# Causal score tiles of at most 256 keys or queries in single PSUM banks, one transfer per shift, and a new order of the steps

**Profiler page.** One profiled execution on the slowest core, in us unless ns is written; L12 is line 12 of the kernel. 1 busy time (PEld: TensorE's weight loads), 2 busy tenths in 40 slices (PEclk: granted clock), 3 DMA queues, 4 the chain that ended last, 5 costly groups with the idle time before them and its releaser, 6 DMA issues. The chain is left out here.

```text
span 552.7 us, 11806 instructions
## 1 busy us (share of the span) xinstructions
PE 450.6 (82%) x4195; PEld 284.4 (51%) x4195; DVE 377.2 (68%) x938; ACT 301.9 (55%) x818; POOL 175.6 (32%) x335
## 2 busy tenths in 40 slices
PE   1677776887788778998899887989998798988893
PEld 0334444544456555765456544545556436567761
DVE  5499999999988885436276769552824617684354
ACT  1488977887879997124672141456471354501152
POOL 3078877888876888010000000000000000130000
PEclk9999999999988999999999989899999888999997
DMA  7920000000001000042207740000013210001311
GB/s 270 283 82 2 1 2 2 2 1 2 2 3 19 10 1 3 7 79 49 41 4 127 143 75 2 2 3 2 15 38 58 58 37 12 7 14 58 87 31 38
DMA packets 25149, 23.12 MB, mean 42 GB/s; under 512 B 9586, under 2 KB 24018, under 8 KB 24658
## 3 DMA queue, kind: packets, MB, share of 16 engines
q1 hardware_dynamic: 25092, 22.38, 17.2%
HBM read 17.33 MB, written 4.81 MB: 40 GB/s over the span
## 5 line engine op out<-in xcount | busy, mean ns | idle before, releaser
L1658 POOL TENSOR_SCALAR SCRATCH<-EB,RW 128x512 f16<-128x512 f32 (+1 forms) x224 | 123.5, 551 | 18.7 <-PE PAIR L987 0.8
L1521 ACT ACTIVATE EB<-PAIR,NM 128x512 f32<-128x512 f32 (+1 forms) x256 | 126.4, 509 | 3.2 <-POOL SCRATCH L1658 0.5
L1617 POOL TENSOR_TENSOR RS<-VE,HALF 128x4 f32<-128x4 f32 x16 | 17.5, 1096 | 308.9 <-DVE VE L1196 186.2
L1279 DVE TENSOR_REDUCE MX<-PAIR 128x2 f32<-128x1024 f32 x64 | 77.6, 1214 | 2.3 <-PE PAIR L966 1.8
L909 PE MATMUL PAIR<-MASK,IDB 128*128 128x256 bf16 x542 | 71.6, 278 | 0.0
L1410 DVE TENSOR_REDUCE NM<-PAIR 128x2 f32<-128x1024 f32 (+3 forms) x64 | 48.9, 819 | 27.4 <-PE PAIR L1089 27.3
L1112 PE MATMUL PAIR<-BIG,KS 98*77 98x512 bf16 (+4 forms) x208 | 56.5, 353 | 11.4 <-DMA BIG<-MT 5.1
L987 PE MATMUL PAIR<-IDH,SCRATCH 128*128 128x128 f16 (+1 forms) x640 | 50.9, 224 | 16.6 <-POOL SCRATCH L1658 16.5
L909 PEld LDWEIGHTS PAIR<-MASK,IDB 128*128 128x128 bf16 x542 | 51.8, 99 | 12.2 <-issue 4.0
L1314 DVE TENSOR_SCALAR SCRATCH<-PAIR 128x1024 bf16<-128x1024 f16 (+1 forms) x80 | 53.6, 675 | 4.7 <-PE PAIR L987 4.5
L1084 PE MATMUL PAIR<-KS,BIG 96*128 96x77 bf16 (+4 forms) x448 | 46.2, 234 | 11.0 <-DVE NM L1410 4.9
(11 more groups left out here) (111 smaller groups left out, 743.1 us busy)
## 6 DMA issues: line engine op xcount, KB each, us to landing
V<-in_v_c SPq DMA_DIRECT2D x1, 2048.0 KB
KS<-in_zeros_c SPq DMA_DIRECT2D x1, 1536.0 KB
q_parts_l<-PARTS SPq DMA_DIRECT2D x12, 128.0 KB
BIG<-q_parts_l SPq DMA_DIRECT2D x4, 384.0 KB
W<-in_weights SPq DMA_DIRECT2D x1, 1216.0 KB, 8.0
Rrows<-in_rows SPq DMA_DIRECT2D x1, 1024.0 KB, 5.9
BIG<-q_parts_l SPq DMA_DIRECT2D x4, 256.0 KB
BIG<-MT SPq DMA_DIRECT2D x56, 4.0 KB
```

Source lines behind the costliest of these rows:

```text
L1279: ins = dve.tensor_reduce(MX[:, g % NR, 0:2], banks[:, :, :], AX_X, ALU.max)
L1521: ins = act.activation(E[:, r, bank, at:at + L.keys], banks[:, bank, at:at + L.keys], ACT.Exp, bias=NM0[:, r, i:i + 1], scale=Scalar.scale ...
L1658: ins = pool.tensor_scalar(PQ[:, r, bank, at:at + L.keys], E[:, r, bank, at:at + L.keys], RW[:, r, i:i + 1], ROUND_HALF, ALU.mult, ALU.add)
```

**Timings so far.**

| | before |
|---|---|
| time, median of three runs | 552.5 us |
| the profiled execution, and its span | 554.5 us, 552.7 us |
| TensorE busy (share of the span) | 450.6 us (82%) |
| VectorE busy | 377.2 us (68%) |
| ScalarE busy | 301.9 us (55%) |
| GpSimd busy | 175.6 us (32%) |
| mean granted TensorE clock | 0.967 |

**Task.**

```python
x = L0(x, ctx)   # a1: self-attention, a2: attention to ctx (both 8-bit quantised, 16 heads), gated MLP
x = L1(x, ctx)   # l1: attention to the 77 rows of ctx, 16 heads, layer norm
x = L2(x, ctx)   # sa: causal self-attention, 16 heads; ca: attention to ctx; MLP; three layer norms
x = L3(x, ctx)   # l3: attention to ctx, 8 heads, with a causal mask; layer norm

# the causal self-attention of L2, where most of the change acts
scores = jnp.einsum('bqhd,bkhd->bhqk', q, k)            # 512 x 512 for each of 16 heads
scores = scores - jnp.triu(jnp.full((Sk, Sk), 1e10), k=1)
att = jax.nn.softmax(scores / sqrt(128), axis=-1)
out = jnp.einsum('bhqk,bkhd->bqhd', att, v)
```

**Modification.** Four things change. In the causal self-attention, `rows` with 128 columns takes one bank for all four heads of a group (one step and one maximum for four heads where there were two of two), `rows` with 256 columns takes one bank for two heads; `tile` with 256 queries takes one bank for two heads, and with 128 queries one bank for four heads (one exponential where there were two). These, `shift_turn` and `return` may now lie in H0, H1 or MB. `shift_stack` is one DMA transfer of both parts instead of two. In the plan the costs and the landing times differ: the three stacking transfers of a split no longer follow one another and land after 2.5, or 4, 5 and 6 us, `shift_stack` costs 0.65 instead of 1.28 us, and rows wait for all three runs. The table BONUS is replaced whole, so the order of the steps changes everywhere, in the quantised part too.

```diff
+for L_ in FLOAT_LAYERS:
+    L_.row_steps = ([(0, 0)] if L_.self_attention else []) + [(c, p) for c in range(L_.self_attention, L_.chunks)
+                                                             for p in range(2)]
+    L_.tile_steps = [(k, p) for k in range(L_.key_tiles) for p in range(2) if (k, p) != (3, 1)]
...
 BONUS = {
-    ('', 'a1', 0): -50, ('', 'a1_o', 0): 24, ('', 'a1_o', 1): -4, ('', 'a2', 0): -890, ('', 'a2', 1): -213,
...
+    ('', 'a1', 0): 15, ('', 'a1', 1): 12, ('', 'a1_o', 0): -72, ('', 'a1_o', 1): -23, ('', 'a2', 0): -161,
...
-    PLACES = {"MB": ("MB",), "PV": ("PV",), "half": ("H0", "H1"), "scores": ("P0", "P1"), "pair": ("P0", "P1", "H")}
+    PLACES = {"MB": ("MB",), "PV": ("PV",), "half": ("H0", "H1"), "scores": ("P0", "P1"), "pair": ("P0", "P1", "H"), "bank": ("H0", "H1", "MB")}
...
-            self.step("SP", ("part",) + key + (part,), b, 0.58, [(source,) + key, ("part",) + key + (part - 1,) if part else None], landing=1.80)
+            self.step("SP", ("part",) + key + (part,), b, 0.58, [(source,) + key], landing=1.80)
         for part in range(3):
             self.step("SP", ("stack",) + key + (part,), b, 0.38,
-                      [("part",) + key + (part,)] + after + ([("stack",) + key + (part - 1,)] if part else []),
-                      landing=3.0 if n < P else 5.5)
+                      [("part",) + key + (part,)] + after, landing=2.5 if n < P else 4.0 + part)
...
+        for c, p in L.row_steps:
+            heads = 4 if sa and c == 0 else 2
+            self.step("PE", ("rows",) + e + (c, p), b,
+                      (0.107 * c + 0.225) * heads / 2 if sa else 0.38 if L.causal else 0.30,
+                      [("stack", w, L.name, b, run) for w in "qk" for run in range(3)] + [older and ("shift",) + older],
+                      take="bank" if sa and c < 2 else "pair")
...
-        self.step("SP", ("shift_stack",) + e, b, 1.28, [("shift_take",) + e], landing=2.0)
+        self.step("SP", ("shift_stack",) + e, b, 0.65, [("shift_take",) + e], landing=2.0)
...
+            self.step("PE", ("tile",) + e + (k, p), b, heads * (n + (P if L.causal else 0)) / 2380, after,
+                      take="bank" if sa and k >= 2 else "pair")
+            self.step("ACT", ("tile_exp",) + e + (k, p), b, 0.10 + 0.00082 * n * heads, [("tile",) + e + (k, p)],
+                      give=("tile",) + e + (k, p), table="exp")
...
                 sp.wait_ge(*shift_taken.at((name, b, i)))
-                for part in range(SHIFT_PARTS):
-                    r = SHIFT_ROW + part
-                    sp.dma_start(QS[r:r + 1, b, GROUP * i:GROUP * (i + 1), :],
-                                 MT[part * GROUP:(part + 1) * GROUP, b, i % 2, :]).then_inc(
-                        *shift_stacked[b][i % 2].tick((name, i), 16))
+                sp.dma_start(QS[SHIFT_ROW:SHIFT_ROW + SHIFT_PARTS, b, GROUP * i:GROUP * (i + 1), :],
+                             MT[0:SHIFT_PARTS * GROUP, b, i % 2, :]).then_inc(
+                    *shift_stacked[b][i % 2].tick((name, i), 16))
...
+                for m in range(GROUP if (c, p) == (0, 0) and L.self_attention else 2):
...
+                        if L.self_attention and c < 2:
+                            out = half_of(key)[:, m * n:(m + 1) * n]
+                        else:
+                            out = pair_of(key)[:, m, lo:lo + n]
...
+                if L.self_attention and c == 0:
+                    ins = dve.tensor_reduce(NM[:, b, i % 2, :, 0], half_of(key).rearrange("p (j c) -> p j c", j=GROUP),
+                                            AX_X, ALU.max, negate=True)
...
+                if k == 3:
+                    src = half_of(key).rearrange("p (r m c) -> p r m c", r=2, m=2)
+                    at = L.places(i, k, 0)
+                    dst = EB[b].rearrange("p (r x) -> p r x", r=2)[:, :, at:at + 2 * P].rearrange(
+                        "p r (m c) -> p r m c", m=2)
...
+                act.activation(dst, src, ACT.Exp, scale=L.scale).then_inc(*tile_exp_ready.tick((name, b, i, k, p)))
```

More of the change, by code:

```diff
@@ L148 @@
 BONUS = {
[7 rows of a table removed]
-    ('', 'sa', 1): 26, ('', 'sa_o', 0): -5, ('', 'sa_o', 1): 53, ('', 'sa_x', 0): -3, ('', 'sa_x', 1): 30,
[72 rows of a table removed]
-    ('take', 'a2_o', 1): -99, ('take', 'ca_o', 0): -14, ('take', 'ca_o', 1): 82, ('take', 'ca_x', 0): -107,
-    ('take', 'ca_x', 1): 506, ('take', 'ff2_x', 1): 49, ('take', 'l1_o', 0): -3, ('take', 'l1_o', 1): 50,
-    ('take', 'l1_x', 0): 36, ('take', 'l1_x', 1): 135, ('take', 'l3_x', 0): 39, ('take', 'l3_x', 1): -47,
-    ('take', 'ln1', 0): 75, ('take', 'ln1', 1): 61, ('take', 'ln2', 1): 48, ('take', 'ln3', 0): -24,
@@ L233 @@
-    ('take', 'ln3', 1): 10, ('take', 'sa_o', 0): -114, ('take', 'sa_x', 0): -58, ('tile', 'ca', 0): -13,
[4 rows of a table removed]
-    ('turn', 'ca_o', 0): -123, ('turn', 'ca_o', 1): -2, ('turn', 'ca_x', 0): -38, ('turn', 'ca_x', 1): 115,
-    ('turn', 'l1_o', 0): 81, ('turn', 'l1_o', 1): -24, ('turn', 'l1_x', 0): -17, ('turn', 'l1_x', 1): 52,
-    ('turn', 'l3_x', 1): -57, ('turn', 'ln1', 0): 41, ('turn', 'ln1', 1): 4, ('turn', 'ln2', 0): 8,
-    ('turn', 'ln2', 1): -116, ('turn', 'ln3', 0): 12, ('turn', 'ln3', 1): 267, ('turn', 'sa_o', 0): -104,
@@ L242 @@
-    ('turn', 'sa_o', 1): -43, ('turn', 'sa_x', 1): -219, ('values', 'ca', 0): 127, ('values', 'ca', 1): -81,
-    ('values', 'l1', 0): 46, ('values', 'l1', 1): 24, ('values', 'l3', 0): 199, ('values', 'sa', 0): 83,
+    ('', 'a1', 0): 15, ('', 'a1', 1): 12, ('', 'a1_o', 0): -72, ('', 'a1_o', 1): -23, ('', 'a2', 0): -161,
+    ('', 'a2', 1): -188, ('', 'a2_o', 0): 3, ('', 'a2_o', 1): 28, ('', 'ca', 0): -153, ('', 'ca', 1): -31,
+    ('', 'ca_o', 0): -13, ('', 'ca_o', 1): 302, ('', 'ca_x', 0): -11, ('', 'ff0', 0): 32, ('', 'ff2', 0): -33,
[4 rows of a table added]
@@ new lines @@
+    ('', 'sa', 0): -11, ('', 'sa', 1): -736, ('', 'sa_o', 0): 55, ('', 'sa_o', 1): -91, ('', 'sa_x', 0): 83,
[71 rows of a table added]
+    ('take', 'a2_o', 1): -402, ('take', 'ca_o', 0): 19, ('take', 'ca_o', 1): 54, ('take', 'ca_x', 0): 1,
+    ('take', 'ca_x', 1): 24, ('take', 'ff2_x', 0): -23, ('take', 'ff2_x', 1): -5, ('take', 'l1_o', 1): -19,
+    ('take', 'l1_x', 0): -36, ('take', 'l1_x', 1): 30, ('take', 'l3_x', 0): 7, ('take', 'l3_x', 1): 130,
+    ('take', 'ln1', 0): 35, ('take', 'ln1', 1): 52, ('take', 'ln2', 0): 113, ('take', 'ln2', 1): 36,
@@ new lines @@
+    ('take', 'ln3', 0): -10, ('take', 'ln3', 1): 1, ('take', 'sa_o', 0): -8, ('take', 'sa_o', 1): -25,
[4 rows of a table added]
+    ('turn', 'a2_o', 0): -28, ('turn', 'a2_o', 1): -55, ('turn', 'ca_o', 1): 123, ('turn', 'ca_x', 1): 1,
[3 rows of a table added]
+    ('turn', 'sa_o', 0): 97, ('turn', 'sa_o', 1): -148, ('turn', 'sa_x', 0): -2, ('turn', 'sa_x', 1): -22,
+    ('values', 'ca', 0): -14, ('values', 'ca', 1): 460, ('values', 'l1', 0): 62, ('values', 'l1', 1): 32,
+    ('values', 'l3', 0): 237, ('values', 'l3', 1): -135, ('values', 'sa', 0): 122, ('values', 'sa', 1): 1,
@@ L379, in split @@
         n, key, left = (SEQ if w == "q" else L.keys), (w, L.name, b), self.parts_left[w]
-        self.steps[source]["after"] += [left] if left else []
+        self.steps[source]["after"] += left or []
         self.step("ACT", ("high",) + key, b, 0.12 + 0.43 * n / SEQ, [source])
@@ L391, in split @@
         for part, source in enumerate(("high", "middle", "lower")):
-            self.step("SP", ("part",) + key + (part,), b, 0.58, [(source,) + key, ("part",) + key + (part - 1,) if part else None], landing=1.80)
+            self.step("SP", ("part",) + key + (part,), b, 0.58, [(source,) + key], landing=1.80)
         for part in range(3):
             self.step("SP", ("stack",) + key + (part,), b, 0.38,
-                      [("part",) + key + (part,)] + after + ([("stack",) + key + (part - 1,)] if part else []),
-                      landing=3.0 if n < P else 5.5)
-        self.parts_left[w] = ("part",) + key + (2,)
+                      [("part",) + key + (part,)] + after, landing=2.5 if n < P else 4.0 + part)
+        self.parts_left[w] = [("part",) + key + (part,) for part in range(3)]
     def tiles(self, L, b):
-        return [("tile", L.name, b, i, k, p) for i in range(L.groups) for k in range(L.key_tiles) for p in range(2)]
+        return [("tile", L.name, b, i, k, p) for i in range(L.groups) for k, p in L.tile_steps]
     def keys_values(self, L, b, after):
@@ L419, in group @@
         older = (L.name, b, i - 2) if i >= 2 else None
-        for c in range(L.chunks):
-            for p in range(2):
-                self.step("PE", ("rows",) + e + (c, p), b, 0.13 * c + 0.24 if sa else 0.42 if L.causal else 0.36,
-                          [("stack", "q", L.name, b, 2), ("stack", "k", L.name, b, 2), older and ("shift",) + older],
-                          take="pair")
-                self.step("DVE", ("row_max",) + e + (c, p), b, (0.34, 0.61, 0.874, 1.14)[c] if sa else 0.72,
```

(102 more changed lines are left out.)

**Forecast.** From 230 us on no engine was taken as the limit, but each group's round trip, two batches interleaved. Savings of 5.5 + 3 + 1 + 2.5 = 12 us gave 540.5 us, range 527 to 555 us.

**After the run.** The kernel now needs 3.6% less time.

The changed kernel takes 531.8 us (median of 4 runs, 529.95 to 533.34); the kernel before, on the same chip, takes 552.6 us. That is 20.8 us less by the medians. The ratio is 0.9642, with a 95% interval of 0.9576 to 0.9708, so 3.6% faster; like every ratio here it leaves out runs in the chip's slower state, one of the kernel before (561.96 us) and one of the later run with the old table (551.9 us). The profiled execution has a span of 527.7 us, against 552.7 us.

What follows compares the result with a forecast made beforehand.

Steps and rivals of the forecast that it cites:

- a shorter hand-off shortens the float part: From 230 us on, group round trips set the end and TensorE has slack, so shorter hand-offs can shorten it; 12 us.
- The new order: Whole kernel, quantised part reshuffled too: order from landing times that let transfers overlap, estimated at 2.5 us with wide margin.
- The single transfer: Shift transfers of 28 groups: one issue of 0.57 us saved each, ten taken as exposed, 5.5 us.
- Places and merged work: PSUM places win back 3 us of TensorE's 4.9 us wait for maxima; merged maxima and exponentials count 1 us.
- The danger named in the forecast: Order misfits the chip, MB steps hold up the chain, quantised part loses a few microseconds: about 560 us.

**Why the prediction was right, and where its terms were wrong.**

The forecast was 540.5 us with a range of 527 to 555, and faster by over 1% with a chance of 0.66; the kernel takes 531.8 us. Direction and range hold, and the gain was put too low, 12 us for 20.8. That a shorter hand-off shortens the float part holds in the main; that two of the four terms come out near their size is in part luck, as their reasons don't.

**The main cause is the searched order together with the new code.** Each alone gives little. All of the new code (single banks, four heads at once, one transfer) in the old order took 546.7 us, 4.6 less than the kernel before beside it. The new order with the old code, as near as that allows, took 544.8 us, 7.0 less. Both together take 20.8 us off, some 9 us more than the sum of 11.6 (from the intervals of the three ratios, 4 to 15 us more). Seen from the code, the order is worth 14.9 us (546.7 to 531.8).

**Where they meet.** Of the 25.0 us by which the two profiled executions differ (the medians give 20.8), 14.6 lie in the causal self-attention, 5.2 in the first context attention and 7.0 in the last. The last is mostly the order: with the new order and the old code it lost 5.1 us, with the new code in the old order 1.5. The first is the single transfer under the new order, told below. The causal self-attention can't be read by itself, since work moves across its end and the granted clock differs: with the attention to the context behind it, it took 183.9 us before, 177.2 with the new code in the old order, 179.5 with the old code near the new order, and 169.6 with both. So here the two come near to adding up: 6.7 and 4.3 us alone, 14.3 together. Part of it is TensorE's busy time. The 886 useful matmuls of the causal self-attention cover 98.7 us before and 90.1 after at the same mean clock of 0.97, and TensorE works in 20 unbroken stretches where it had 64: small scores run on, and each break shows a whole matmul. That this is the reason is argued, not tried by itself. With the new code in the old order they cover 92.3 us at a clock of 1.00, but the stage stays at 122.5 us: fillers take the room (24.4 us for 11.5). That the fillers weren't what held it up was tried: with those in the stage cut to two fifths, the kernel took 545.4 us and the stage 121.3.

**The single transfer (forecast 5.5 us): right in size, not in its reason.** The forecast took ten issues of 0.57 us as exposed (which makes 5.7 and not 5.5). With the transfer split in two again and all else kept, the kernel took 537.7 us, 5.9 more. But 5.3 us of it lie in the first context attention, with one wait for a shift that is 2.75 us long where it was 1.14; TensorE is idle only 1.3 us more there, and busy 4.0 us more with the same matmuls, as the granted clock falls to 0.50 (1.2 GHz) for 10.2 us behind that wait. What the second transfer costs is mostly this slow stretch. In the old order one transfer saved nothing in this stage (68.7 us for 68.9).

**Places and merged work (forecast 3 + 1 us): right in size.** With the small scores back in pairs, two heads at a time, near the new order, the kernel took 536.4 us, 4.6 more. It is a net figure: the causal self-attention lost 17.8 us and the stretch behind it won 8.3 back. The reason given was TensorE's wait for maxima, 4.9 us before. That wait is 0.9 us in the changed kernel, 2.0 us with the new code in the old order, and 1.3 us with the small scores back in pairs near the new order. So the banks do shorten it, but so does the order without them, and the 4.6 us can't be put down to this wait.

**The new order (forecast 2.5 us): the step that failed, in size and in reason.** The forecast counted it last, as a consequence of landing times that let transfers overlap. With the new code, it measured 14.9 us. And the landing times don't make the gain by themselves: with the old code and the old order as priority, the mended times alone took 559.05 us where the kernel before took 551.9, so 7.2 us slower; with the new code added it was 544.5 us. From there to 531.8 us, 12.7 us, only the order differs, in favour of the searched one. The old table under the mended times and the new code gave 547.1 us. Whether a search under the old times would have found as good an order was not tried.

**Why the mended times alone cost time.** For the keys and queries of the causal self-attention, the plan now assumes that the row scores start 14.5 us after the first transfer is issued; the old plan assumed 21.7. The chip took 20.4 us before (289.73 to 310.08) and 20.5 us after (285.58 to 306.08); with the mended times alone it took 22.8 (289.65 to 312.41). The DMA queue's timeline of the changed kernel (start, us the issues span) shows the twelve transfers of the first batch, six to DRAM and six back (stacking):

```profile
285.58 2.88 SPq L831 DMA_DIRECT2D q_parts_sa<-PARTS  x3
288.51 0.60 SPq L831 DMA_DIRECT2D k_parts_sa<-PARTS  x1
289.21 1.38 SPq L851 DMA_DIRECT2D BIG<-q_parts_sa  x3
291.02 1.19 SPq L831 DMA_DIRECT2D k_parts_sa<-PARTS  x2
292.32 7.58 SPq L851 DMA_DIRECT2D KS<-k_parts_sa  x3
```

and the chain that ended last shows what that did (start, us, what):

```profile
287.94 2.28 DMA q_parts_sa<-PARTS
...
291.63 7.92 DMA k_parts_sa<-PARTS
...
299.61 6.42 DMA KS<-k_parts_sa
```

The third part of the queries, with only stores ahead of it, lands 2.28 us after its issue starts; the third part of the keys, sent behind the stacking transfers of the queries, 7.92 us. The plan assumes 2.38 us for both, 0.58 for the issue and 1.8 to land. The Trainium skill states that within one queue of a DMA engine descriptors start in order, though they are pipelined (DMA: Bandwidth & Descriptors, Two DMAs through the same engine are not ordered); these 7.92 us agree with it. That this queueing makes the 7.2 us was not tried by itself. TensorE's waits for transfers in that run, 9.3 and 6.7 us at the longest, are of that size, but its granted clock was lower too, 0.90 for 0.97 in the causal self-attention, and with the new code the same times cost nothing clear of noise (544.5 us, and 546.7 us in the old order with the old times). The changed kernel pays as well: TensorE stands 6.75 us unfilled, and then runs slowly. Its windows (length, PE, PEld, DVE, ACT, POOL busy, then PEclk):

```profile
299.00:306.00 7.00, 0.33 (x4) 0.05 (x1) 1.81 (x7) 0.00 (x0) 0.75 (x1) 0.81 0.66 96
306.00:309.80 3.80, 3.72 (x20) 2.29 (x21) 2.37 (x3) 0.00 (x0) 0.00 (x0) 0.50 0.00 0
309.80:316.00 6.20, 5.78 (x56) 4.14 (x55) 6.18 (x8) 0.59 (x1) 0.00 (x0) 0.97 0.01 3
```

**The danger named in the forecast** came in its smallest part: the quantised part, whose order changed too, lost 2.1 us, and 2.7 us with the old code near the new order.

What stays open: which moves within the new order make its gain. It was taken as a whole, since the steps of two batches and neighbouring layers interleave. The old code could only be run near the new order, and with the transposes and returns still free to lie in MB (about half did). The split by stretch rests on one profiled execution of each kernel, and where the clock falls differs between executions.

**What to carry to other kernels.**

Where an order is fixed at build time, judge new code together with a new search of the order: here the code was worth 4.6 us in the old order and 13.0 in the new one. Measure both together, and replay one on the other before saying which did it. Landing times in a plan should be taken from a trace in which the neighbouring transfers are in flight: here the plan's 14.5 us for a round trip stood against 20.5 on the chip. When a stage's useful TensorE time drops, look at the granted clock and the overlap with fillers before calling it saved work, and at the stages on both sides before calling a stage shorter. A wait of TensorE can cost more than its length, by the clock behind it.

**What the hardware showed that was not expected.**

- A transfer of the same 128 KB from PARTS to DRAM landed in 2.28 us behind two like it and in 7.92 us when three stacking transfers of 384, 256 and 128 KB had been issued ahead as well; with the old code under the mended times the same chain shows 9.77 us.
- After 6.75 us in which TensorE stood idle, the granted clock was 0.50 (1.2 of 2.4 GHz) for 3.8 us of work, and a 512-column matmul took 0.61 to 0.63 us where it takes 0.38 us at full clock. The kernel before bridged the same transfers with 18 fillers straight before the scores, and started at 1.00.
- Two stretches with the same 886 useful matmuls differ by 8.6 us in busy time at the same mean clock of 0.97 (98.7 and 90.1 us). The first has 64 unbroken stretches of TensorE work, the second 20; that the breaks make the difference is argued from the overlap of the ends, not tried by itself.
- One wait of 2.75 us in place of 1.14 us was followed by 10.2 us at a granted clock of 0.50, and the stage took 5.3 us more, 4.0 of them busy time.
